# One list of steps for each engine in place of one common plan, in a three-part audio kernel (token mixing, attention, mixture of experts)

### What is the reference?

```python
# token part: four small dense layers with tanh, then a strided 15-tap convolution: 750 -> 375 tokens
for i in range(2):  out = tanh(out @ W_in[i] + b_in[i])
out = abs(core_diag) * out * out
for i in range(2):  out = tanh(out @ W_out[1 - i] + b_out[1 - i])
h = conv(pad(out), filter, stride=2)
# attention: causal, relu instead of softmax, divided by the row's number
n = layernorm(h)
logits = where(causal, (n @ Wq.T) @ (n @ Wk.T).T, 0)
h = h + (relu(logits) / row_count) @ (n @ Wv.T) @ Wo.T
# mixture of 16 experts, the two best of each token weighted by a softmax over their two logits
n = layernorm(h)
gates = softmax over top2(n @ gate_w + gate_b)
moe = sum over e of gates[e] * (relu(n @ w1[e] + b1[e]) @ w2[e] + b2[e])
out = h + layernorm(n + moe) * gamma + beta
```

### Which lines change?

The common list is replaced by five lists, one for each engine. Each list holds the steps that have a part on that engine, and no step is added or dropped: 200 steps on TensorE, 133 on ScalarE, 143 on VectorE, 20 on GpSimd and 8 on SyncE, as before. The bodies of the steps, their waits, buffers and DMAs are unchanged, and so is SyncE's order. What changes is the order of steps on the four other engines. The front of the new lists (the list of TensorE to in0.4, that of ScalarE to A1.5, that of VectorE to A1.7), and the places around the groups' ends:

```diff
-        plan = """
-            T0.0 S0.0 S0.8 T0.1 T0.2 T1.0 T0.3 T1.1 S0.5 T0.4 T1.2 T2.0 S0.1 T0.5 T1.3 S0.2 T0.6 T1.4 T0.7
-            T2.1 T3.0 S0.3 S0.4 T0.8 T1.5 A0.0 T2.2 T1.6 A0.1 T1.7 T2.3 T3.1 A0.2 S0.10 T1.8 T2.4 A0.3 S0.6
-            A0.4 T3.2 A0.5 T2.5 T2.6 T3.3 A0.6 T3.4 T2.7 A0.7 A0.8 S0.11 T2.8 A0.9 T3.5 A0.10 T3.6 A0.11
-            T3.7 A0.12 A0.13 A1.0 S0.12 S0.13 T3.8 A1.1 A1.2 A1.3 gate0.0 in0.0 gate0.1 A1.4 gate0.2 gate0.3
-            gate0.4 out0.0 in0.1 A1.5 gate0.5 in0.2 out0.1 in0.3 gate0.6 out0.2 gate0.7 A1.6 in0.4 out0.3
...
-            gate1.2 in0.15 out0.14 gate1.3 A2.4 out0.15 A2.5 F0.0 F0.1 in1.0 in1.1 gate1.4 F0.2 out1.0
...
-            out1.10 gate1.15 A3.2 out1.11 in1.12 A3.3 gate2.0 in1.13 out1.12 gate2.1 A3.4 out1.13 A3.5
-            in1.14 in1.15 out1.14 gate2.2 gate2.3 in2.0 A3.6 out1.15 gate2.4 in2.1 F1.0 F1.1 gate2.5 A3.7
...
-            in3.0 out2.15 gate3.4 in3.1 F2.0 F2.1 gate3.5 out3.0 F2.2 in3.2 F2.3 out3.1 gate3.6 in3.3 out3.2
...
-        """.split()
-
-        def walk(stages):
-            for step in plan:
+        plan = {
+            "tensor": """
+                T0.0 S0.8 T0.1 T0.2 S0.1 T0.3 S0.2 T0.4 T1.0 S0.4 T1.1 T0.5 T2.0 T1.2 T2.1 T3.0 A0.0 T1.3 T2.2 A0.1
+                A0.2 T1.4 A0.3 T2.3 A0.4 T2.4 A0.5 T3.1 T3.2 T1.5 A0.8 T2.5 A0.9 T3.3 T3.4 A0.12 A0.13 A1.0 A1.1
+                T3.5 A1.2 in0.0 in0.1 A1.3 out0.0 in0.2 out0.1 A1.4 out0.2 A1.5 in0.3 in0.4 out0.3 in0.5 out0.4
...
+                A1.12 out0.11 in0.13 A1.13 out0.12 A2.0 out0.13 A2.1 in0.14 A2.2 in0.15 out0.14 A2.3 out0.15 in1.0
+                F0.1 A2.4 out1.0 A2.5 in1.1 in1.2 out1.1 in1.3 out1.2 in1.4 out1.3 in1.5 out1.4 in1.6 A2.8 out1.5
...
+                A3.0 out1.12 A3.1 in1.13 A3.2 in1.14 out1.13 A3.3 out1.14 in1.15 A3.4 out1.15 A3.5 in2.0 F1.1 in2.1
...
+                in2.14 out2.13 in2.15 out2.14 in3.0 out2.15 in3.1 out3.0 F2.1 out3.1 in3.2 in3.3 out3.2 in3.4
...
+            "scalar": """
+                S0.0 T0.1 T0.2 T0.3 T0.4 T1.1 T0.5 T0.6 T1.2 T2.1 A0.0 T1.3 A0.1 T2.2 A0.2 A0.3 T2.3 A0.4 A0.5 T3.1
+                T1.4 T2.4 T3.2 A0.8 T1.5 T2.5 T1.6 T3.3 A0.10 A0.12 T3.4 A1.0 A1.1 T2.6 T3.5 A1.2 in0.0 in0.1 A1.3
+                in0.2 A1.4 T3.6 in0.3 in0.4 A1.5 in0.5 in0.6 in0.7 A1.8 in0.8 in0.9 in0.10 A1.10 in0.11 in0.12
+                A1.12 in0.13 A2.0 A2.1 in0.14 A2.2 in0.15 A2.3 F0.0 in1.0 F0.2 A2.4 in1.1 in1.2 A2.5 in1.3 in1.4
...
+            "vector": """
+                T0.0 S0.3 S0.8 T0.2 S0.1 S0.2 T0.4 T1.0 S0.5 S0.4 T0.6 T2.0 T0.7 S0.6 T1.2 T0.8 T3.0 A0.2 T2.2 T1.4
+                A0.3 A0.5 T2.4 A0.6 A0.7 T3.2 T1.6 A0.9 A0.10 T1.7 A0.11 T3.4 A0.13 T1.8 T2.6 gate0.0 T2.7 gate0.1
+                A1.2 gate0.2 gate0.3 gate0.4 gate0.5 T2.8 A1.3 gate0.6 T3.6 A1.5 gate0.7 T3.7 A1.6 gate0.8 gate0.9
+                gate0.10 A1.7 gate0.11 T3.8 gate0.12 A1.9 A1.10 gate0.13 gate0.14 A1.11 gate0.15 A1.13 A2.2 gate1.0
+                gate1.1 gate1.2 gate1.3 A2.3 gate1.4 F0.2 F0.3 A2.5 gate1.5 F0.4 gate1.6 A2.6 gate1.7 gate1.8
...
+            "gpsimd": """
+                T0.7 S0.10 S0.11 S0.12 S0.13 A0.6 T1.7 F0.0 T2.7 A1.6 T3.7 F0.3 F1.0 A2.6 A3.6 F1.3 F2.0 F2.3 F3.0
+                F3.3""",
+            "sync": """
+                A0.12 A1.12 F0.5 A2.12 F1.5 A3.12 F2.5 F3.5""",
+        }
+
+        def walk(engine, stages):
+            for step in plan[engine].split():
...
-            walk({"S": setup, "T": stage_t, "A": stage_a, "F": stage_f, "gate": gate})
+            walk("vector", {"S": setup, "T": stage_t, "A": stage_a, "F": stage_f, "gate": gate})
...
```

40 lines of the change are left out of this document (20 added, 20 removed).

### What does the profiler show before the change?

The page is one execution under the profiler, slowest core; times in us unless marked ns, Lnnn a source line. Parts: engine busy times, 40 slices in busy tenths (PEclk is TensorE's granted clock), DMA queues, the critical chain, the costliest instruction groups (busy, mean ns, idle before and its releaser), DMA issues.

```text
span 226.5 us, 2793 instructions
## 1 busy us (share of the span) xinstructions
PE 185.6 (82%) x932; PEld 88.1 (39%) x932; DVE 110.4 (49%) x279; ACT 94.7 (42%) x222; POOL 36.2 (16%) x50
## 2 busy tenths in 40 slices
...
GB/s 125 123 148 129 103 141 89 0 4 0 0 3 99 244 206 0 3 0 51 215 251 37 1 34 10 112 251 184 0 5 38 67 241 234 7 35 0 0 0 34
DMA packets 23584, 18.26 MB, mean 81 GB/s; under 512 B 14834, under 2 KB 19892, under 8 KB 23569
## 3 DMA queue, kind: packets, MB, share of 16 engines
...
...
## 4 chain that ended last, share of the span: by engine, by line
PE 59%; DVE 12%; issue 12%; ACT 8%; DMA 3%; ACTq 2%; POOL 1%; POOLq 1%; DVEq 0%
PE z L922 18%; PE y L931 15%; PE z L825 4%; PE a L866 3%; PE z L808 3%; DMA x_in<-in_x_dram 3%; PE a L857 3%; ACT hid L448 2%; PE a L896 2%; PE z L814 2%; PE a L845 1%; PE a L887 1%; PE y L905 1%; PE a L872 1%; ACT buf_a L386 1%
## 5 line engine op out<-in xcount | busy, mean ns | idle before, releaser
L448 ACT ACTIVATE hid<-z 128x375 f32<-128x375 f32 x128 | 54.6, 481 | 49.2 <-PE z L922 49.0
L922 PE MATMUL z<-xg,w_s 64*128 64x375 f32 x256 | 59.0, 541 | 1.4 <-DVE xg L757 1.4
L931 PE MATMUL y<-hid,w_s 128*64 128x375 f32 x256 | 54.5, 504 | 3.2 <-ACT hid L448 3.2
L757 DVE TENSOR_TENSOR xg<-xa_t,gate_all 128x375 f32<-128x375 f32 x64 | 34.7, 559 | 33.5 <-PE z L922 29.8
L922 PEld LDWEIGHTS z<-xg,w_s 64*128 64x128 f32 x256 | 20.2, 191 | 32.9 <-ACT hid L448 24.0
L931 PEld LDWEIGHTS y<-hid,w_s 128*64 128x64 f32 x256 | 13.0, 136 | 33.4 <-ACT hid L448 26.8
L507 POOL TENSOR_TENSOR stat_A<-stat_A,minus_half 125x6 f32<-125x6 f32 x4 | 5.3, 1325 | 92.7 <-DVE stat_A L569 92.7
L507 POOL TENSOR_TENSOR stat_F<-stat_F,minus_half 125x6 f32<-125x6 f32 x4 | 6.0, 1506 | 50.4 <-DVE stat_F L569 50.4
L680 DVE SCALAR_TENSOR_TENSOR attn<-a,causal_cap 125x125 f32<-125x125 f32 (+1 forms) x16 | 5.5, 352 | 13.7 <-PE a L857 11.7
L507 POOL TENSOR_TENSOR stat_T<-stat_T,minus_half 125x6 f32<-125x6 f32 x4 | 5.6, 1394 | 30.3 <-DVE stat_T L569 30.3
L866 PE MATMUL a<-attn,xn 125*64 125x375 f32 (+2 forms) x48 | 8.0, 481 | 2.6 <-DVE attn L680 2.6
...
## 6 DMA issues: line engine op xcount, KB each, us to landing
gate_all<-gates_dram SPq DMA_DIRECT2D x56, 187.5 KB, 4.7
...
w_s<-in_L_ffn_w_dram SPq DMA_DIRECT2D x1, 512.0 KB, 10.2
...
```

The costliest lines, as they stand in the source:

```text
L448: act.activation(hid[:, n % HID, b], z[e % 2][b][:, 0:TO], ACT.Relu).then_inc(hid_ready.sem, 1)
L757: nc.vector.tensor_tensor(xg[:, n % XG], xa_t[g % 2][:], gate_all[:, e], ALU.mult).then_inc(xg_ready.sem, 1)
L922: mm(z[e % 2][b][:, 0:TO], w1_s[f, e, :], xg[f, n % XG], start=True, stop=True).then_inc(z_done.sem, 1)
L931: ins = mm(y[g % 2][b * D:(b + 1) * D, 0:TO], w2_s[:, e, :], hid[:, (E * g + e) % HID, b], start=e == 0, stop=e == E - 1)
```

### How fast was the old version?

| what | us |
|---|---|
| median of 3 runs (226.37 to 230.53) | 227.31 |
| the profiled execution | 228.51 |
| its span, first to last instruction | 226.5 |
| TensorE busy | 185.6 |
| VectorE busy | 110.4 |
| ScalarE busy | 94.7 |
| GpSimd busy | 36.2 |

### What was expected?

Experts bound by TensorE, with only idle gaps winnable; the front by group 0's dependent chain. 228.5 - 10.15 (front) - 5.7 (gaps) = 212.65, median 1.2 lower: 211.5 us; range 207 to 217, chance 0.64.

### Faster or slower?

Change in run time: -5.5%.

The changed kernel took 214.87 us (median of four runs, 213.40 to 217.24), the kernel before 227.19 us beside it: a ratio of 0.945, 95% interval 0.938 to 0.952. Forecast were 211.5 us, a ratio of 0.930.

The account below looks back on a forecast made before the run.

Parts of the forecast that it names:

- S0.6 later than 29: Sign of being wrong: VectorE's S0.6, which waits for gate_last's second load, begins after 29 us; forecast wait end 26.0.
- Part 1: Group 0's chain up to A0.0: A0.0 starts at 28.1 instead of 30.26 us, -2.1.
- gate_last's landing: Second load of gate_last, which S0.6 on VectorE waits for: issued at 22.30, landed by 28.9, taken as 26.0 us.
- Rival 2: gate_last lands as late as 37.04 us, S0.6 holds T1.2 and T0.8 to 39.1: 222.5 us in all, chance 0.10.
- Part 2: A0.0 to gates_t: half rate costs +1.8, then a shorter chain; gates_t at 60.5 against 66.87 us, -6.4 in all.
- rival 3: TensorE at half rate from A0.0 to the experts: +18 and +2 us, 231.5 us in all, chance 0.09.
- The squares beside the subtractions: T2.2's squares on VectorE fall beside GpSimd's first weight subtraction: +0.6 us taken, bounds 0 and 2 x 1.07.
- Part 3: gates_t to in0.3: in0.3 done at 79.3 against 89.45 us, -10.15 in all for the front.
- Part 4: TensorE's gaps among the experts: 4.5 + 4.7 - 2.8 = 6.4, less 0.7 for new gaps, -5.7 us.
- F0's gap: Wait at F0 as gate1.2 and gate1.3 stand ahead of A2.3 on VectorE: F0.0 late by 1.7 us.
- A3.3 late by 1.1: Among the experts, A3.3 on VectorE is delayed likewise by gating products awaiting their loads: 1.1 us.
- Rival 1: Clock stays at 2.4 GHz at A0.0 and A0.12: 205.7 to 208.5, say 207 us, chance 0.17.

Follow-up runs that it names:

- the longer execution: First profiled execution of the changed kernel, its longest run: 217.24 us.
- the second execution: The unaltered changed kernel run once more beside its variants; its profiled execution took 214.22 us, the median was 214.10 us, ratio 0.938 to the kernel before.
- the filled kernel: Changed kernel plus 28 extra matmuls on TensorE between T3.0 and A0.0, read by nothing: 214.83 us, ratio 0.932 to the kernel before.
- The caps-first kernel: Changed kernel with A2.3 ahead of gate1.2 and A3.3 ahead of gate2.2 on VectorE: 210.74 us, ratio 0.921 to the kernel before.
- the filled kernels: Changed kernel, S0.6 behind A0.3, A2.3 and A3.3 moved ahead, extra matmuls before A0.12 and A1.0: 206.0 us; with more before T3.2: 203.71 us.
- The last kernels: Changed kernel, S0.6 behind A0.3, A2.3 and A3.3 moved ahead: 205.06 us without extra matmuls, 203.71 us with them before T3.2, A0.12 and A1.0.

### Why was the prediction right, and where it missed?

The direction and the mechanism were right, the gain too large by 3.4 us. Of the signs named beforehand, the longer execution shows one of being wrong, S0.6 later than 29 (30.19), and misses three of being right (A0.0 at 32.16, gates_t at 63.96, the experts from 74.29 on); the second shows none of being wrong. xa stood 1.85 us behind A0.6's start in both, not 1.5.

- **Part 1**, up to the power: right (power at 24.48 and 24.91, forecast 24.6). The term that was mis-sized is gate_last's landing: 26.0 was taken, "nearer the issue", with 28.9 as the latest by the queue's order. S0.6's wait ended between 27.93 and 30.19, so A0.0 came at 29.91 to 32.16 instead of 28.1: no gain in one execution, a loss of 1.9 in the other. The load was issued at 23.07 to 23.45, where I had taken 22.30 over from before, and landed 4.9 to 6.7 us later; it stands behind the first sample's w1 loads on SyncE. Rival 2 (held to 37) named the right wait with far too large a price.
- **Part 2**, half rate behind A0.0: right, 1.8 forecast, 1.3 to 1.5 measured in the first execution and some 2.4 in the second, and the clock was back by 36, against rival 3. The squares beside the subtractions were mis-sized: 0.6 taken, 1.8 and 1.1 measured, and 2.2 where they fell wholly inside (3.18 for two in place of 1.0). The rule that the prediction cites from the Trainium skill's page "SBUF — State Buffer", section "🔬 SBUF: two separate sides", would take up to 2.5 from them, by the estimate given there. The traces agree in that no loss went above that bound; the filled kernel came near it, while in the second execution my 0.6 was nearer. What I had gained too little on was the way from A0.4 to gates_t: 19.7 to 19.9 us, against 21.2 forecast. So gates_t was late by 1.5 to 3.5, less than A0.0 (1.8 to 4.1).
- **Part 3**, gates_t to in0.3: 18.8 forecast, 18.3 and 17.3 measured. In the second execution in0.3 is done at 79.3, exactly as forecast, by luck: this gain and the errors of parts 1 and 2 cancel.
- **Part 4**: F1 and F2 hidden, right; F0's gap 1.38 against 1.7, right; A3.3 late by 1.1, mis-sized: 2.11 and 1.87 of idle, and the half rate that followed it (some 1.6 us) was not in the sum. Hence 122.7 instead of 121.15. The caps-first kernel shows that the place of two steps on VectorE was worth 5.2 us of this stretch, and that the gates' way through DRAM was not the bound there; at gate1.4 of the filled kernels it was.
- **The sum**: 212.65 for a profiled execution. The second one took 214.22, and the difference is part 4's. The first had 3 us more in the front. The 1.2 us that I took off for the median did not carry over: the second execution lies at its median.
- Rival 1 (full rate all through) didn't come. The last kernels, in a front where S0.6 no longer waits, show 2.3 us where it took 3; over half of them were lost again behind in the execution that was profiled.
